# Adding the two blended terms on VectorE before the centring product, for the destination blocks of a gated unit

**Profiler page.** One profiled execution on the slowest core, in us unless ns is written; L12 is line 12 of the kernel. 1 busy time (PEld: TensorE's weight loads), 2 busy tenths in 40 slices (PEclk: granted clock), 3 DMA queues, 4 the chain that ended last, 5 costly groups with the idle time before them and its releaser, 6 DMA issues. The chain is left out here.

```text
span 2803.0 us, 52096 instructions
## 1 busy us (share of the span) xinstructions
PE 2307.9 (82%) x14940; PEld 1874.9 (67%) x14940; DVE 2197.2 (78%) x8441; ACT 1748.6 (62%) x4440; POOL 1238.8 (44%) x1193
## 2 busy tenths in 40 slices
PE   5657777898899588999999999199999998877663
PEld 1246666777889456667777665188899997766653
DVE  9788878786687279998888999488888878887541
ACT  1156666785577477665555666265666668899741
POOL 7767777717600388321111222466444000265176
PEclk9878888998999799999999999599999999999887
DMA  4467558999999645554444443334444329854672
GB/s 119 128 194 205 179 150 263 300 271 274 279 281 297 198 146 173 167 160 134 135 139 136 132 151 120 118 112 128 135 127 141 110 90 284 248 165 135 176 197 71
DMA packets 626104, 488.23 MB, mean 174 GB/s; under 512 B 51242, under 2 KB 514597, under 8 KB 625812
## 3 DMA queue, kind: packets, MB, share of 16 engines
q1 hardware_dynamic: 593044, 453.29, 54.3%
q0 software_dynamic: 32768, 31.53, 4.7%
HBM read 291.59 MB, written 213.95 MB: 180 GB/s over the span
## 5 line engine op out<-in xcount | busy, mean ns | idle before, releaser
L234 POOL TENSOR_TENSOR b_g_ln_rstd<-b_g_ln_var,minus_half 128x4 f32<-128x4 f32 x126 | 155.0, 1230 | 490.3 <-DVE b_g_ln_var L218 490.3
L246 ACT ACTIVATE c_n_hn<-c_n_x,c_n_ln_shift,c_n_ln_rstd 128x128 f32<-128x128 f32 x784 | 326.6, 512 | 0.2 <-issue 0.2
L447 POOL DMA_INDIRECT c_arena<-d_x,at_src x100 | 99.9, 999 | 305.5 <-DMA c_arena<-s_x 279.9
L447 POOL DMA_INDIRECT b_e_x<-d_x,at_src x100 | 111.9, 1119 | 221.5 <-DMA b_e_x<-s_x 194.1
L1794 ACT ACTIVATE b_g_zn<-b_p_y,b_g_ln_rstd 128x128 f32<-128x128 f32 x504 | 144.1, 372 | 102.7 <-POOL b_g_ln_rstd L234 102.6
L1853 PE MATMUL b_p_y<-b_center,b_g_eT 128*128 128x128 f32 x1008 | 198.8, 279 | 7.5 <-DVE b_g_eT L1691 7.5
L1854 PE MATMUL b_p_y<-b_center,b_g_nT 128*128 128x128 f32 x1008 | 195.7, 276 | 0.0
L2181 PE MATMUL c_n_t<-ident,c_n_hn 128*128 128x128 f32 x784 | 120.5, 277 | 91.0 <-ACT c_n_hn L246 46.4
L2075 PE MATMUL c_p_f<-c_w_w_film,c_arena 128*128 128x256 f32 x800 | 176.8, 379 | 0.0
L1853 PEld LDWEIGHTS b_p_y<-b_center,b_g_eT 128*128 128x128 f32 x1008 | 152.6, 190 | 33.6 <-DVE b_g_eT L1691 30.0
L1775 ACT ACTIVATE b_g_zT<-b_p_z,g_all 128x512 f32<-128x512 f32 x126 | 85.2, 676 | 142.4 <-PE b_p_z L1837 74.5
(11 more groups left out here) (283 smaller groups left out, 7505.1 us busy)
## 6 DMA issues: line engine op xcount, KB each, us to landing
n_x<-a_n_y SPq DMA_DIRECT2D x98, 256.0 KB, 4.4
n_h<-a_n_h SPq DMA_DIRECT2D x98, 256.0 KB, 4.5
b_g_h<-n_h SPq DMA_DIRECT2D x98, 256.0 KB, 2.9
b_g_x<-n_x SPq DMA_DIRECT2D x98, 256.0 KB, 3.6
n_x<-b_g_y SPq DMA_DIRECT2D x98, 256.0 KB, 2.0
c_n_x<-n_x SPq DMA_DIRECT2D x98, 256.0 KB, 3.4
a_n_x<-in_x SPq DMA_DIRECT2D x97, 256.0 KB, 4.5
out<-c_n_y SPq DMA_DIRECT2D x97, 256.0 KB
```

The costliest lines, as they stand in the source:

```text
L234: self.nc.gpsimd.tensor_tensor(self.part(self.m.rstd, b)[:, 0], self.part(self.m.var, b)[:, 0], minus_half[0:self.rows, :], ALU.pow).then_ ...
L246: last = self.nc.scalar.activation(out[:, t], x[:, t], ACT.Relu, bias=self.column(self.m.shift, b, t), scale=self.column(self.m.rstd, b, t))
L447: nc.gpsimd.indirect_dma_start(out=self.x(b)[:, t], out_offset=None, in_=table, in_offset=bass.IndirectOffsetOnAxis(ap=column(b * TPB + t) ...
```

**Old kernel.**

| What | us |
|---|---|
| median of three runs | 2810.9 |
| profiled execution, its own time | 2804.73 |
| profiled execution, span of the trace | 2803.0 |
| TensorE busy (matmul) | 2307.9 (82%) |
| VectorE busy | 2197.2 (78%) |
| ScalarE busy | 1748.6 (62%) |
| GpSimd busy | 1238.8 (44%) |

**Computes.**

```python
messages = segment_sum(nodes[edge_src] @ W_msg.T + b_msg, edge_dst)
msg = messages + mean(nodes, axis=0)
gi = msg @ w_ih.T + b_ih
gh = nodes @ w_hh.T + b_hh
r = sigmoid(i_r + h_r)
z = sigmoid(i_z + h_z)
n = tanh(i_n + r * h_n)
h_next = (1.0 - z) * n + z * nodes
out = ln_gamma * (h_next - mu) * rsqrt(var + LN_EPS) + ln_beta
out = out + messages
x = x + out
```

**Patch.** For a destination block a new step `sum_rows` on VectorE adds `nT` to `eT` in place, and `back` then multiplies the sum once per tile; for node blocks the two products stay. The step has lag 8 and stands in VectorE's list between `spreads` and `variance`, which have lag 9.

```diff
+        def sum_rows(i):
+            b = self.d(i)
+            if b is not None:
+                dve.wait_ge(s["e"], i + 1)
+                e = self.eT[:, i % self.ED, 0:DBLK]
+                nc.vector.tensor_tensor(e, e, self.nT[:, i % self.ND, 0:DBLK], ALU.add).then_inc(s["h"], 1)
...
         return [(12, with_sums), (12, with_gamma), (12, with_beta), (6, step), (6, step_sums), (8, difference), (12, finish), (8, blend),
-                (9, statistics), (9, parts), (9, spreads), (9, variance)]
+                (9, statistics), (9, parts), (9, spreads), (8, sum_rows), (9, variance)]
...
         def back(i):
-            n = self.rows(i)
-            pe.wait_ge(s["e"], i + 1)
+            n, b = self.rows(i), self.d(i)
+            if b is None:
+                pe.wait_ge(s["e"], i + 1)
+                parts = ((self.eT, self.ED), (self.nT, self.ND))
+            else:
+                pe.wait_ge(s["h"], b + 1)
+                parts = ((self.eT, self.ED),)
             if i >= 2:
                 pe.wait_ge(s["zn"], i - 1)
             for t in range(TPB):
-                to, part = self.p_y[i % 2][0:n, t * P:(t + 1) * P], slice(t * n, (t + 1) * n)
-                nc.tensor.matmul(to, self.eT[:, i % self.ED, part], c.center[:, :], start=True, stop=False)
-                last = nc.tensor.matmul(to, self.nT[:, i % self.ND, part], c.center[:, :], start=False, stop=True)
+                for k, (part, depth) in enumerate(parts):
+                    last = nc.tensor.matmul(self.p_y[i % 2][0:n, t * P:(t + 1) * P], part[:, i % depth, t * n:(t + 1) * n], c.center[:, :],
+                                            start=k == 0, stop=k == len(parts) - 1)
             last.then_inc(s["back"], 1)
```

More of the change, by code:

```diff
@@ L1592, in __init__ @@
             w.landing("g_h", self.HD), w.landing("g_x", self.XD), w.landing("g_window", self.WD), w.landing("g_stored", self.YD))
-        names = ("turned", "hT", "gate_r", "gate_n", "gate_z", "r", "z", "u", "v", "n", "d", "e", "back", "zn", "weighted", "biased", "y",
+        names = ("turned", "hT", "gate_r", "gate_n", "gate_z", "r", "z", "u", "v", "n", "d", "e", "h", "back", "zn", "weighted", "biased", "y",
                  "summed", "tT", "tR", "with_sums")
```

**After the run.** About level: a run takes 0.47% more time than it did.

| What | before | after |
|---|---|---|
| median, us | 2809.89 (6 runs) | 2821.55 (6 runs) |
| ratio to before, 95% interval | | 1.0047 (1.0032 to 1.0062) |
| profiled execution, its own time, us | 2804.73 | 2819.9 |
| span of the trace, us | 2803.0 | 2818.2 |
| VectorE busy, us | 2197.2 | 2210.1 |

The kernel became slower by 11.7 us by the medians. 224 weight loads fewer are 28 blocks times four products times two records for each product; some matmul records are missing from the trace after (14566 beside 14716 loads), so the loads are the safer count.

The account below looks back on a forecast made before the run. A loop of VectorE's long position, destination products, gates and sums was taken to bound each pair: 1.45 - 0.87 = 0.58 us more, 16 us over 28 pairs, so 2810.9 + 16 = 2827 us, 8 times in 10 between 2804 and 2840.

Parts of the forecast that it names:

- The stall: Before the destination products: the new VectorE pass, queued behind the node block's statistics and spread, delays their start by 1.45 us.
- The saving: In TensorE's centring of each destination block: four of eight products go, worth 0.87 us.
- The net: Per pair of destination and node block: 1.45 - 0.87 = 0.58 us more; 28 pairs give 16 us.
- That VectorE's free time would not help: Before the addition of the sums: VectorE's idle 1.36 us per pair is unusable, since that addition waits for TensorE's sums.
- The other side: If VectorE's idle time takes up the pass, 28 times 0.87 us go: 2787 us; faster by over 0.3%: chance 0.14.

**Why the prediction was right.**

The cause that was forecast is the one the runs show: **the new VectorE pass stands behind the statistics of another block, the destination products wait for it there, and what this wait costs per pair is more than four products save.** A pair is one destination block and one node block; it took 12.81 us before and 13.32 us with the change. With the pass in its place, the products waiting for it and all eight of them kept, the pair grew by 1.32 us (2848.07 us beside 2811.63 for the kernel before). With the pass in its place, eight products and nobody waiting for it the kernel took 2810.11 us, as before. With the change whole but the pass moved right behind the blend it took 2808.84 us. As made, the change took 2821.55 us beside 2809.89.

- *The stall.* The pass was forecast to come behind the statistics and the spread (a short step of the norm) of the node block before, and to make the products start 1.45 us later (the two starts it names, 1519.75 and 1518.31, give 1.44). The wait alone measured 1.32 us. The forecast let the pass start about when the spread ends and put 0.15 us between its end and the product, for which it named no row. In the trace the pass starts 0.08 us after the spread has started, since it does not need it, and the products start 0.06 us after the pass has ended.
- *The saving.* Four products were put at 0.87 us, half the distance of eight. In the change as made, removing them was worth 14.13 - 13.32 = 0.81 us per pair. Nearly all of it arrived, and the trace shows why: the products start so late that ScalarE had emptied the PSUM bank that TensorE's next turn (the transposes of the next block) needs at 1515.57 (L1761, 1515.03 for 0.54 us), before the products began at 1515.71.
- *The net.* 0.58 us per pair were forecast, 0.51 us measured (13.32 against 12.81); 16 us forecast, 11.7 by the medians. Stall and saving were both put too high, by 0.13 and 0.06 us, and the two errors partly cancel.
- *That VectorE's free time would not help.* It was argued that VectorE's idle 1.36 us per pair lie in front of the addition of the sums, closed off by TensorE's sums of the position before. The trace shows it: in the pair after, VectorE still idled there for 1.46 us.
- *The other side was priced wrongly.* It was said that if VectorE's idle time took up the pass, the whole saving of 24 us would count and the kernel end at 2787 us. With the pass moved behind the blend, where it delays the products by only some 0.15 us, the kernel took 2808.84 us. And with no pass at all and four products, the term `nT` left out of the destination blocks, it took 2799.67 us, 12 us less than before instead of 24. The step of this price that failed is that TensorE's time would shrink by what is removed from it: the next turn waited for its PSUM bank, which ScalarE empties (lifts into SBUF) only after lifting the sums. With those two lifts exchanged the same work took 2788.53 us beside 2806.11 us for the kernel before. With the pass behind the blend TensorE also waited, by the timeline 0.31 us per pair, around the product `p_n`, whose bank VectorE has to read into `uT` first; the pass ahead of `uT` seems to make it late, but no run took that wait away.

TensorE showed over 99% busy from 1200 to 1600 us before the change, and that reading invites the mistake. The Trainium skill, "Perfetto Trace Analysis", section "Matmuls", advises to let independent groups of matmuls rotate through PSUM banks so that emptying one overlaps the next group. This kernel's turn has one bank, and the traces agree: with four products and no pass the turn waited for ScalarE to empty it and came 1.33 us after the products had started, and 0.88 us once the bank was emptied earlier. No run gave the turn a second bank.

**What to carry to other kernels.**

When a step is added between two engines, look at its place in the in-order queue before its duration: the same 0.62 us pass cost 1.32 us per pair where the products waited for it behind another block's statistics, and nothing in the same place when nobody waited for it. VectorE's free time, 1.36 us per pair, did not help the waiting products, because it lay at another point of its queue. When work is taken off a full engine, look for what was hidden under that work (here a PSUM bank emptied late by ScalarE); the saving goes only so far as the next such wait. Its room can be read from the timeline before the change: ScalarE's lift of the bank ended 0.57 us ahead of the turn that needed it, and where the turn waited for the lift it started 0.15 us after its end, which leaves 0.42 us. Without the pass 0.38 us of the 0.87 arrived, and 0.72 with the bank emptied earlier.

**What the runs showed of the hardware that was not expected.**

In these traces VectorE starts a pass before the one ahead of it has ended, if it does not depend on it. A pass of 0.62 us on 128x448 is followed after 0.54 us (blend at 1513.22, the statistics of another block at 1513.76), and the new pass started 0.08 us after a spread of 0.16 us. Right behind the blend, whose result it reads and whose semaphore it waits for, the same pass started 0.66 us after it, in the timeline of the kernel with the pass moved there:

```profile
1503.41 0.62 DVE L1692 TENSOR_TENSOR b_g_eT<-b_g_dT,b_g_zT 128x448 f32<-128x448 f32 x1
1504.07 0.62 DVE L1700 TENSOR_TENSOR b_g_eT<-b_g_eT,b_g_nT 128x448 f32<-128x448 f32 x1
1504.61 0.88 DVE L194 BATCH_NORM_STATS2 b_g_ln_stats<-b_p_y 128x6 f32<-128x128 f32 x4
```

So here a dependent neighbour starts 0.12 us later than an independent one. The Trainium skill, "Perfetto Trace Analysis", section "Optimizing Scalar/DVE Operations", says that the write's acknowledgement overlaps with the next instruction; the 0.08 us of overlap here agree. Where the next instruction waits for the result they are lost, and 0.04 us more.
